# Feed-forward banks turned by one, the low-bit test turned round, and some late work moved

**Trace summary.** How to read it: one execution, slowest core, us unless ns; L and a number is a source line. 1 busy time by engine, 2 the same in 40 slices (tenths; PEclk the granted TensorE clock), 3 DMA queues, 4 the chain that set the end, 5 groups by cost and what they waited for, 6 DMA issues and landing times. The chain is left out here.

```text
span 411.0 us, 7908 instructions
## 1 busy us (share of the span) xinstructions
PE 376.9 (92%) x2562; PEld 177.0 (43%) x2562; DVE 342.1 (83%) x754; ACT 328.7 (80%) x398; POOL 82.4 (20%) x93
## 2 busy tenths in 40 slices
PE   3997999998999999999999899998969979999993
PEld 2763432322333232233233243333335858777772
DVE  5798888899798889999789997999778795968654
ACT  2358799998799999999999999998867735656562
POOL 4148220000000000100000100121016250817251
PEclk9998899998899999999999999999989998999998
DMA  5056395942423111322211210000000000000000
GB/s 160 26 155 204 110 235 178 335 116 63 129 87 86 38 38 38 121 89 87 86 38 38 81 34 2 0 2 1 2 3 2 0 0 2 26 0 26 2 26 26
DMA packets 17925, 27.67 MB, mean 67 GB/s; under 512 B 3396, under 2 KB 9156, under 8 KB 17892
## 3 DMA queue, kind: packets, MB, share of 16 engines
q1 hardware_dynamic: 14652, 21.32, 17.2%
q0 software_dynamic: 3248, 6.03, 5.3%
HBM read 20.00 MB, written 7.34 MB: 67 GB/s over the span
## 5 line engine op out<-in xcount | busy, mean ns | idle before, releaser
L651 ACT ACTIVATE p_sb<-ps 128x1024 f32<-128x1024 f32 x272 | 252.9, 1113 | 13.0 <-PE ps L1123 12.9
L1144 PE MATMUL ps<-p_sb,v_quad 128*9 128x512 f32 (+3 forms) x1280 | 147.1, 543 | 0.0
L830 DVE TENSOR_SCALAR p_sb<-p_sb 128x1024 f32<-128x1024 f32 x192 | 127.6, 692 | 13.8 <-ACT p_sb L651 12.7
L1123 PE MATMUL ps<-q_st,k_st 48*128 48x512 f32 (+3 forms) x640 | 115.7, 431 | 11.1 <-ACT p_sb L651 7.8
L1123 PEld LDWEIGHTS ps<-q_st,k_st 48*128 48x128 f32 x640 | 53.9, 189 | 115.3 <-ACT p_sb L651 104.2
L839 DVE SCALAR_TENSOR_TENSOR p_sb<-p_sb,msk 128x512 f32<-128x512 f32 (+1 forms) x80 | 47.7, 596 | 8.5 <-ACT p_sb L651 8.2
L711 ACT ACTIVATE gf<-ps,sc_sb 128x512 f32<-128x512 f32 x32 | 22.1, 690 | 32.9 <-PE ps L1224 32.9
L517 POOL TENSOR_TENSOR v_quad<-v_all,zeros 128x144 f32<-128x144 f32 x16 | 10.4, 655 | 174.0 <-PE ps L1144 174.0
L1144 PEld LDWEIGHTS ps<-p_sb,v_quad 128*9 128x9 f32 x1280 | 21.0, 89 | 47.1 <-issue 32.3
L840 DVE TENSOR_SCALAR p_sb<-p_sb 128x512 f32<-128x512 f32 (+1 forms) x80 | 37.9, 473 | 0.0
L513 POOL TENSOR_TENSOR rstd<-var_eps,neg_half 128x4 f32<-128x4 f32 x13 | 17.1, 1315 | 94.2 <-DVE var_eps L732 94.0
(11 more groups left out here) (123 smaller groups left out, 377.2 us busy)
## 6 DMA issues: line engine op xcount, KB each, us to landing
q_st<-q_parts SPq DMA_DIRECT2D x24, 192.0 KB
k_st<-k_parts SPq DMA_DIRECT2D x48, 96.0 KB
q_parts<-part SPq DMA_DIRECT2D x32, 64.0 KB
k_parts<-part SPq DMA_DIRECT2D x32, 64.0 KB
w_hi<-in_h POOLq DMA_DIRECT2D x1, 2048.0 KB, 14.2
w_all<-in_h SPq DMA_DIRECT2D x1, 2048.0 KB, 9.5
k_st<-k_parts POOLq DMA_DIRECT2D x16, 96.0 KB, 2.9
q_st<-q_parts POOLq DMA_DIRECT2D x8, 192.0 KB, 3.8
```

The source lines that it names most:

```text
L651: act.activation(p_sb[:, s % PBUF, 2 * half:2 * half + 2, :], ps[:, slot:slot + 2, :], ACT.Exp, scale=SCALE).then_inc(exp_done, 1)
L830: i = dve.tensor_scalar(p, p, LO, HI, ALU.max, ALU.min)
L1123: i = pe.matmul(ps[:, 2 * slot + bank, first:first + TILE - c0], k_st[rows, kb // NB, key:key + 128], q_st[rows, t, hp * TILE + c0:(hp + 1 ...
L1144: i = pe.matmul(ps[32 * head:32 * head + VW, B_ACC + t % 2, c0:], v_quad[:, kb, head, :], p_sb[:, s % PBUF, 2 * unit + bank, first:first + ...
```

**Old kernel.**

| | before |
|---|---|
| time, median of 3 runs | 408.87 us (408.31 to 409.72) |
| the profiled execution's own time | 412.89 us |
| its span in the profile | 411.0 us |
| TensorE busy (matmul) | 376.9 us, 92% |
| VectorE busy | 342.1 us, 83% |
| ScalarE busy | 328.7 us, 80% |
| GpSimd busy | 82.4 us, 20% |
| mean granted TensorE clock | 0.97 |

**Reference program.**

```python
def _L0_attn_ref(x, W_DQ, W_UQ, W_QR, W_DKV, W_UK, W_UV, W_KR, W_O):   # 16 heads of 8 + 4 (rope) dims
    ...
    Q = jnp.concatenate([Qc, Qr], axis=-1)
    K = jnp.concatenate([Kc, Kr], axis=-1)
    scores = jnp.clip(jnp.einsum('bhqd,bhkd->bhqk', Q, K), -80.0, 80.0)
    scores = jnp.where(causal, scores, -jnp.inf)
    weights = jax.nn.softmax(scores / jnp.sqrt(jnp.float32(d_qk)), axis=-1)
    attn = jnp.einsum('bhqk,bhkd->bhqd', weights, V)
    ...
    return attn @ W_O

def _L0_ffn_ref(x, w1_w, w1_s, ...):          # 128 -> 512 -> 512 -> 512 -> 128
    h = jax.nn.silu(_tlin(x, w1_w, w1_s)) * _tlin(x, w2_w, w2_s)
    h = jax.nn.gelu(_tlin(h, h1_w, h1_s), approximate=False)
    h = jax.nn.gelu(_tlin(h, h2_w, h2_s), approximate=False)
    return _tlin(h, w3_w, w3_s)

x = x + _layernorm(_L0_attn_ref(_layernorm(x), ...))
x = x + _layernorm(_L0_ffn_ref(_layernorm(x), ...))
```

**Modification.**

`tensor_segment`, `scalar_segment` and `vector_segment` use bank `(pos + 1) % 6` instead of `pos % 6`. The loop over segments 1 and 2 is written out, so that the entries of `between` with t = 1 also take effect. On TensorE the flag is tested for 0, with the block without low bits first. In the last quad, `make_x1`, `stats_ffn` and `norm_ffn` of tile 1 come one or two steps later, so that `evacuate` in step (3, 1) stands ahead of `make_x1`. For tile 3, `stats_att`, `make_x1` and `stats_ffn` go behind h2 products of segment 0, `norm_ffn` and `ffn_input` into segment 1, with TensorE's transposes, ScalarE's copy and GpSimd's two roots moved to match.

```diff
--- before.py
+++ after.py
@@ -366,7 +366,7 @@
 
             segment(-1, "first", None)
             segment(0, "mid", "first")
-            with eng.Fori(1, NT - 1) as t:
+            for t in range(1, NT - 1):
                 segment(t, "mid", "mid")
             segment(NT - 1, "last", "mid")
 
@@ -560,7 +560,7 @@
 
             pool.sem_inc(o_ready, 1)
 
-            between = {(-1, 3): [(root, ("ffn", 2))], (0, 1): [(root, ("att", 3))], (0, 2): [(root, ("ffn", 3))]}
+            between = {(-1, 3): [(root, ("ffn", 2))], (0, 3): [(root, ("att", 3)), (root, ("ffn", 3))]}
 
             def gpsimd_segment(t, kind, prev):
                 if prev == "mid":
@@ -671,7 +671,7 @@
             between = {
                 (-1, "gate", 1): [(gated_hi, 0)], (-1, "gate", 2): [(gated_hi, 1)],
                 (-1, "gate", 3): [(gated_hi, 2), (gated_hi, 3), (evacuate_last,)],
-                (0, "h1", 2): [(copy_attnT, NT - 1, B_MID)], (0, "h2", 0): [(ffn_input_hi, 2)], (0, "down", 0): [(ffn_input_hi, 3)]}
+                (0, "h1", 2): [(copy_attnT, NT - 1, B_MID)], (0, "h2", 0): [(ffn_input_hi, 2)], (1, "h1", 3): [(ffn_input_hi, 3)]}
             act.wait_ge(scales_ready, 1)
 
             def scalar_segment(t, kind, prev):
@@ -687,7 +687,7 @@
                             act.activation(y_sb[:, cols], ps[:, TAIL_DOWN[half], 0:TILE // 2], ACT.Copy, scale=sc_sb[:, 4 * MB:4 * MB + 1]).then_inc(tail_y, 1)
                         continue
                     act.wait_ge(ff_mm, done("mm", t, kind, prev, pos))
-                    bank = ps[:, pos % FF_BANKS, :]
+                    bank = ps[:, (pos + 1) % FF_BANKS, :]
                     if stage == "gate":
 
                         other, before = earlier(("gate",), pos, 2, MB)
@@ -919,7 +919,7 @@
             vector_extra = {
                 (1, 3): [(all_lo,)], (1, 4): [(any_lo,)],
                 (2, 4): [(stats_att, 0)], (2, 5): [(make_x1, 0)], (2, 6): [(stats_ffn, 0)], (2, 8): [(copy_flag,), (norm_ffn, 0)],
-                (3, 0): [(stats_att, 1)], (3, 1): [(make_x1, 1)], (3, 2): [(stats_ffn, 1)], (3, 4): [(norm_ffn, 1)],
+                (3, 0): [(stats_att, 1)], (3, 2): [(make_x1, 1)], (3, 4): [(stats_ffn, 1)], (3, 6): [(norm_ffn, 1)],
                 (3, 8): [(ffn_input, 0)], (3, 11): [(ffn_input, 1)], (3, 12): [(stats_att, 2)]}
 
             def vector_step(q, s):
@@ -950,8 +950,8 @@
 
             between = {
                 (-1, "up", 3): [(make_x1, 2), (stats_ffn, 2)], (-1, "h1", 0): [(normalise, NQ - 1, NT - 1)],
-                (0, "h1", 1): [(norm_ffn, 2)], (0, "up", 1): [(stats_att, 3)], (0, "h2", 0): [(ffn_input, 2), (make_x1, 3)],
-                (0, "up", 2): [(stats_ffn, 3)], (0, "h2", 1): [(norm_ffn, 3)], (0, "down", 0): [(ffn_input, 3)]}
+                (0, "h1", 1): [(norm_ffn, 2)], (0, "h2", 0): [(ffn_input, 2)], (0, "h2", 1): [(stats_att, 3)], (0, "h2", 2): [(make_x1, 3)],
+                (0, "h2", 3): [(stats_ffn, 3)], (1, "h1", 1): [(norm_ffn, 3)], (1, "up", 1): [(ffn_input, 3)]}
 
             def output_stats(t):
 
@@ -1229,7 +1229,7 @@
             between = {
                 (-1, "up", 3): [(weigh, NQ - 1, NSTEP - 3), (weigh, NQ - 1, NSTEP - 2), (weigh, NQ - 1, NSTEP - 1)], (-1, "h1", 0): [(turn, NQ - 1, NT - 1)],
                 (0, "h1", 2): [(turn_attn, 3, B_MID)], (0, "up", 0): [(project, 3, B_MID)],
-                (0, "h2", 0): [(turn_x1, 2, (xTl_ready, 2))], (0, "down", 0): [(turn_x1, 3, (xTl_ready, 3))]}
+                (0, "h2", 0): [(turn_x1, 2, (xTl_ready, 2))], (1, "h1", 3): [(turn_x1, 3, (xTl_ready, 3))]}
 
             def turn_output(t):
 
@@ -1273,10 +1273,10 @@
             def tensor_segment(with_lo):
                 def segment(t, kind, prev):
                     for pos, stage, m in products(kind):
-                        bank = pos % FF_BANKS
-
-                        here = [p for p, _, _ in products(kind) if p < pos and p % FF_BANKS == bank]
-                        there = [p for p, _, _ in products(prev) if p % FF_BANKS == bank]
+                        bank = (pos + 1) % FF_BANKS
+
+                        here = [p for p, _, _ in products(kind) if p < pos and (p + 1) % FF_BANKS == bank]
+                        there = [p for p, _, _ in products(prev) if (p + 1) % FF_BANKS == bank]
                         if here or there:
                             p = (here or there)[-1]
                             name = "dve" if FFN_PLAN[p][0] in ("gate", "up") else "act"
@@ -1313,11 +1313,11 @@
 
             pe.wait_ge(ffnw_in, 48)
             pe.wait_ge(ffnw_hi, 48)
-            with pe.If(flag[0] != 0):
-                ffn_tiles(pe, tensor_segment(True))
+            with pe.If(flag[0] == 0):
+                ffn_tiles(pe, tensor_segment(False))
                 turn_last()
             with pe.Else():
-                ffn_tiles(pe, tensor_segment(False))
+                ffn_tiles(pe, tensor_segment(True))
                 turn_last()
 
 
```

**After the run.** Change in run time: -1.5%.

The changed kernel takes 403.24 us (median of 4 runs, 402.29 to 404.69), against 408.86 us (408.31 to 409.72) of the kernel before, timed beside it. Between the medians that is 5.6 us, or 1.4%, faster; the ratio is 0.985, with a 95% interval of 0.981 to 0.989.

The account below looks back on a forecast made before the run. TensorE was taken to bind from 304 us on, ScalarE's exponentials before that. The terms summed as 408.87 - 0.6 - 2.5 - 4.4 + 1.8 + 0.8 = 404.0 us, expected between 401.5 and 406.8.

Parts of the forecast that it names:

- The start of the feed-forward part: Switch into the feed-forward part: turned test and freed bank let ScalarE start 2.3 us earlier, clock about 0.2; 2.5 us gained.
- The evacuation: Last quad of attention: evacuating before x plus norm shortens waits of TensorE (1.33 us) and ScalarE (1.30); 0.6 us gained.
- Segment 0: Feed-forward segment 0: moving tile 3's work removes a 2.8 us TensorE wait and 1.6 us of slow matmuls; 4.4 us gained.
- Segment 1: Feed-forward segment 1: tile 3's norm (1.1) and input split (0.7) give back 1.8 us, plus 0.8 for the clock.
- The term for a second fall of the clock: Segment 1: about half of a further 1.6 us lost if the clock falls again, entered as 0.8 us.
- The end: End of the kernel, after VectorE's last work: the prediction's sum has no term for it.
- The written-out segments: Loop over the middle segments: it shows no gap on TensorE, so writing it out brings nothing.
- The way to the other side: Jump's delay stays, VectorE's segment 1 overload stalls TensorE 4 us, clock slower in both mid segments: 410.5 us; slower, chance 0.04.

**Why the prediction was right, and where its terms were off.**

The kernel became 5.6 us faster (408.86 to 403.24), where 4.9 had been forecast. The main cause is that two pauses of TensorE in the feed-forward part went away or shrank, one of 2.55 us at its start and one of 2.80 us in its segment 0: with the test alone turned back the part from the last exponential's end to the last segment's wait took 2.67 us longer and the kernel 405.3 us, with tile 3's work alone put back 2.47 us longer and 405.4 us. These two make up 5.14 of the 5.44 us by which that part became shorter between the two profiles (91.80 to 86.36). Both sums hold a slower clock behind the pauses. With only the segments written out, where the clock did not fall behind the second pause, the part took 89.34 us, so that profile bears out 2.98 of the 5.44 us.

- **The start of the feed-forward part, forecast 2.5 us, was 2.52 us.** Its reason was right: TensorE waited for its jump over the unused block. The branch's record lasts 3.4 to 3.7 us in the three profiled kernels that jump there, and the product behind it starts 0.16 to 0.17 us after its end. The Trainium skill, in "Runtime: NRT & Kernel Launch", section "Instruction fetch mechanics", says that a taken branch to a target outside the engine's two loaded pages must fetch the page by DMA first; the trace agrees, with one instruction packet of 16,384 bytes that starts 1.0 us after the branch does, and one more 0.7 to 0.8 us after its end. The bank was needed too, but only behind the turned test: with the banks alone put back TensorE waited 1.28 us for the last exponential, the clock fell behind the wait (0.57 over 4 us), and the part took 1.24 us longer; with the test alone put back and the banks turned the pause was 2.53 us, as before.
- **The evacuation, forecast 0.6 us, was 1.40 us.** The step that failed is the one that had the accumulator, which the copy reads, end near 277.65, and so the copy start only 0.6 us earlier. I took that for the end of the weighing group beside it, but the copy does not wait for that group: in the changed kernel it starts 0.21 us after the group begins, and TensorE does not wait for the copy. With x plus norm put back ahead of it, VectorE waits 0.30 us for GpSimd's root and works 1.14 us on x plus norm before it copies; the waits of 1.33 us (TensorE) and 1.30 us (ScalarE) are back, and the exponentials end 1.40 us later.
- **Segment 0, forecast 4.4 us gained, gained 4.3**, in part by luck: 1.97 us of it are waits (2.80 down to 0.83), 0.35 are transposes that moved on to segment 1, which the forecast left out, and the rest is mostly the clock. The new wait of 0.83 us was not forecast: the low half of h2 3 now stands behind x plus norm of tile 3 on VectorE, which itself waits 0.90 us for GpSimd's root. The forecast took the fall of the clock behind the 2.8 us pause for granted. It happened in two of the three profiled kernels that have this pause (before, and with tile 3's work put back) and not in the third (only the segments written out). Against that third one the move gained 2.98 us in segment 0 (26.95 to 23.97) and lost 1.83 in segment 1 (19.40 to 21.23), 1.15 us net; with the fall it was worth 2.47.
- **Segment 1, forecast 2.6 us lost, lost 1.5**, of which 1.0 is TensorE's wait for the last low half of the gated product, 0.40 before and 1.42 now, and about 0.35 the transposes that moved there. The forecast charged norm and split of tile 3 in full, 1.8 us, because VectorE had no idle time in segment 1. It had some before the change, ahead of the place where the norm now stands, so part of the 1.8 us was hidden (the line stands below). The term for a second fall of the clock (0.8) did not come about: the clock stays at 1.00 behind the wait of 1.42 us.
- **The end, forecast as nothing, lost 0.77 us.** The turned test moves a jump over the unused block to TensorE's end. It lasts 3.43 us there (394.08 to 397.51) and TensorE has nothing left to do, but an instruction packet of 0.88 us that follows it runs on the DMA engines among the last stores, whose packets then take 1.83 us instead of 1.12; the stores land after 2.4 us instead of 1.9. The four kernels that end with that jump end 2.87 to 3.57 us after VectorE's last work, the four that do not at 2.25 to 2.33. With the unused block left out the end was 2.25 us again, and the kernel took 402.4 us.
- **The written-out segments, forecast as nothing, brought nothing by themselves**: alone they took 408.84 us (ratio 1.001, 0.998 to 1.005). They are what lets tile 3's norm and split stand in segment 1.

VectorE's idle time in segment 1 before the change, by its timeline:

```profile
346.07 0.69 DVE L988 TENSOR_TENSOR g1l<-gf,g1h 128x512 fp32r<-128x512 f32 x1 [1.76 <-ACT g1h L712]
```

The terms as measured between the two profiles: 1.40 + 2.52 + 4.31 - 1.53 + 0.14 - 0.77 = 6.07 us. With the kernel that has only the segments written out in the place of the one before, which spares the clock's fall behind the second pause, they are 1.40 + 2.98 - 0.85 = 3.53 us. The 5.6 us between the medians lie between the two. How often the clock falls behind the second pause in executions that were not profiled is not known. The way to the other side that the prediction named did not come about: the jump's delay went away, and VectorE's extra load in segment 1 cost 1.5 us and not the clock of two segments.

**What to carry to other kernels.**

Let the block that is run follow its test directly, and look at where the jump over the other block then falls: here its instruction loads shared the DMA engines with the last stores. When an engine that is off the critical path holds up a small operand, move its other work to where the waiting engine has queued work, and check by the trace what the moved work now stands ahead of. A pause has a sure price, its length, and an unsure one, the clock behind it; a forecast should carry the second as a chance.

**What the runs showed of the hardware.**

- The record of TensorE's jump over the unused block lasts 3.33 to 3.75 us in the seven kernels profiled with two blocks, at the start or at the end. The same test fallen through takes 0.07 to 0.08 us, and with one block left there is no long record. The Trainium skill ("Advanced Engine Details and Errata", section "Control Flow Timing") gives about 108 ns for a compare-and-branch; by the traces the test that is fallen through takes less, the jump over a block of this size over thirty times as long, and there the measurement decides.
- The same pause of TensorE, 2.80 to 2.82 us, was followed by a granted clock of 0.57 over 4 us with tile 3's work put back and of 1.00 over 4 us with only the segments written out. Behind a wait of 1.28 us with the banks put back it was 0.57 over 4 us, behind one of 1.42 us in segment 1 of the changed kernel 1.00. The length of the pause alone does not decide it.
- A load of 16,384 bytes of instructions lengthens stores that run beside it: the last 544 store packets took 1.12 us in each of the four kernels without such a load there, and 1.70, 1.83, 2.26 and 2.28 us in the four with one.
- In identical attention code the clock fell for some microseconds in some executions and not in others, which made one stretch of before 3.1 us longer: more than most single parts of this change are worth. Landmarks inside the trace were steady to a tenth of that: from the last exponential's end to the last segment's wait 86.36 us in the changed kernel, 86.33 us with the unused block left out and 86.43 us with x plus norm put back.
